# First attention: the heads' scale and norm one tile earlier, the last normalizers ahead of the third quarter's statistics

## The diff under test

In the loop over tiles `head_scale` of the quarter before goes from the fifth tile of a quarter to the fourth, and `head_norm` from the sixth to the fifth. The maximum `top(k - 3)` goes from the fourth to the sixth. In the tail the second half of the third quarter's statistics, which led the last normalizers, now stands behind the last heads' variance. `top(1)` goes from there to behind the last row variance, where half of the third quarter's maximum was. The two halves of that maximum are one again, at the place of the second half; `x_top` has four columns in place of five.

```diff
--- before.py
+++ after.py
@@ -467,14 +467,6 @@
                 step.link(dve.tensor_reduce(m.x_top[:, k:k + 1], m.XN[:, quarter(k), :].rearrange("p i f -> p (i f)"),
                                             AX, ALU.max, apply_absolute_value=True))
 
-            def half_top(k, half):
-
-                dve.wait_ge(sm.x_normed, QT * (k + 1))
-                rows = slice(QT * k + QT // 2 * half, QT * k + QT // 2 * (half + 1))
-                at = k if half == 0 else QUARTERS
-                step.link(dve.tensor_reduce(m.x_top[:, at:at + 1], m.XN[:, rows, :].rearrange("p i f -> p (i f)"),
-                                            AX, ALU.max, apply_absolute_value=True))
-
             def quantize_weights(at):
 
                 if at == 0:
@@ -509,20 +501,19 @@
                     if at == 2:
                         head_squares(k - 1)
                         head_variance(k - 1)
+                    if at == 3:
+                        head_scale(k - 1)
                     if at == 4:
-                        head_scale(k - 1)
-                    if at == 5:
                         head_norm(k - 1)
                     if at == 7:
                         next_statistics(k - 1, range(4))
-                    if at == 3 and k > 2:
+                    if at == 5 and k > 2:
                         top(k - 3)
             last = QUARTERS - 1
-            next_statistics(last - 1, range(4, QT))
             normalizers(last)
             head_squares(last)
             head_variance(last)
-            top(last - 2)
+            next_statistics(last - 1, range(4, QT))
             head_scale(last)
             head_norm(last)
             dve.wait_ge(sm.hidden, QUARTERS)
@@ -536,7 +527,7 @@
             dve.wait_ge(sm.row_stats, 2 * QUARTERS - 1)
             row_variance(dve, step, m, quarter(last))
             dve.sem_inc(sm.variance, 1)
-            half_top(last - 1, 0)
+            top(last - 2)
             root(QUARTERS + last)
             rows = quarter(last)
             step.link(dve.scalar_tensor_tensor(m.row_tmp2[:, rows], m.row_mean[:, rows], -1.0, m.row_rstd[:, rows], ALU.mult, ALU.mult))
@@ -544,7 +535,7 @@
             for i in range(QT * last + QT // 2, TILES):
                 ins = normalize(dve, m, m.XN[:, i, :], i)
             step.link(ins)
-            half_top(last - 1, 1)
+            top(last - 1)
             top(last)
 
         @block.tensor
@@ -1838,7 +1829,7 @@
         with ExitStack() as early:
             m.C = ctx.enter_context(nc.sbuf_tensor("C", [P, TILES, E], F32))
             m.XN = m.C
-            m.x_top = ctx.enter_context(nc.sbuf_tensor("x_top", [P, 5], F32))
+            m.x_top = ctx.enter_context(nc.sbuf_tensor("x_top", [P, 4], F32))
 
             with ExitStack() as l0:
                 m.scope = l0
```

## What the kernel has to compute

```python
def _layernorm(x, axis=-1, eps=1e-05):
    m = jnp.mean(x, axis=axis, keepdims=True)
    v = jnp.var(x, axis=axis, keepdims=True)
    return (x - m) / jnp.sqrt(v + eps)

# first attention (_L0_xattn_ref), 8 heads of 16, after the decay matrix D
    C = qk * D
    normalizer = jnp.maximum(jnp.abs(C.sum(-1, keepdims=True)), jnp.exp(-max_log_D))
    h = jnp.einsum('bhst,bhtd->bhsd', C / (normalizer + EPS), vh)
    mean = h.mean(-1, keepdims=True)
    var = ((h - mean) ** 2).mean(-1, keepdims=True)
    hn = (h - mean) / jnp.sqrt(var + LN_EPS)
    hn = hn * out_w.reshape(nh, dh)[None, :, None, :]

# x is 64 x 64 x 128
x = x + jnp.tanh(g_xattn[0]) * _L0_xattn_ref(_layernorm(x), ctx_1024, ctx_1024, ...)
x = x + jnp.tanh(g_ffn[0]) * _L0_ffn_ref(_layernorm(x), ...)   # quantizes its input by max(abs(.)) over all of it
...
```

## Baseline

| | |
|---|---|
| median of three runs | 312.19 us (311.41 to 313.08) |
| the profiled execution's own time | 312.75 us |
| its span on the slowest core | 309.7 us |
| spans of the 8 cores | 307.5 to 309.7 us |
| busy: PE, DVE, ACT, POOL | 231.6, 223.4, 167.1, 112.0 us |
| products of the loop (L422 x32) | 21.9 us busy, from 64.9 us; the last starts at 123.3 us |
| VectorE idle before L422, until ScalarE's L706 | 8.6 us in 10 waits |

### Its profile

How to read it: one execution, slowest core, us unless ns; L and a number is a source line. 1 busy time by engine, 2 the same in 40 slices (tenths; PEclk the granted TensorE clock), 3 DMA queues, 4 the chain that set the end, 5 groups by cost and what they waited for, 6 DMA issues and landing times. The chain is left out here.

```text
span 309.7 us, 5565 instructions; the slowest of 8 cores (307.5 to 309.7 us)
## 1 busy us (share of the span) xinstructions
PE 231.6 (75%) x1968; PEld 172.9 (56%) x1968; DVE 223.4 (72%) x541; ACT 167.1 (54%) x337; POOL 112.0 (36%) x152
## 2 busy tenths in 40 slices
PE   0499894579999999201676528789998369999996
PEld 0499892356777776200322105268797238888875
DVE  5699876976788788786399988662761364797782
ACT  2138792025565878542898639446271026866740
POOL 9784013310365863633855300096700000012211
PEclk9999999999999999955598855985997576999999
DMA  5889990400000000001469536200003100620001
GB/s 126 255 213 154 137 256 30 96 12 0 2 2 0 2 3 1 0 0 37 50 181 328 75 53 75 32 2 2 0 2 55 20 1 0 185 92 0 1 0 34
DMA packets 40663, 19.47 MB, mean 63 GB/s; under 512 B 28820, under 2 KB 37116, under 8 KB 40332
## 3 DMA queue, kind: packets, MB, share of 16 engines
q1 hardware_dynamic: 40156, 18.99, 28.6%
q10 hardware_dynamic: 480, 0.13, 0.2%
HBM read 17.99 MB, written 1.13 MB: 62 GB/s over the span
## 5 line engine op out<-in xcount | busy, mean ns | idle before, releaser
L602 PE MATMUL banks<-q_masked,k_pad 128*128 128x256 f32 x128 | 39.3, 435 | 0.0
L1581 POOL TENSOR_TENSOR KT<-KT,stage_xt 128x512 f32<-128x512 f32 x6 | 7.8, 1295 | 73.4 <-DVE stage_xt L1610 73.4
L706 ACT ACTIVATE decay<-banks 128x512 f32<-128x512 f32 x32 | 19.0, 597 | 25.7 <-PE banks L609 25.4
L422 DVE TENSOR_TENSOR c_t<-banks,decay 128x512 f32<-128x512 f32 x32 | 21.9, 689 | 10.1 <-ACT decay L706 8.6
L1659 ACT ACTIVATE W_raw<-banks,b_cols 128x512 f32<-128x512 f32 x32 | 21.1, 686 | 10.4 <-PE banks L1681 9.5
L602 PEld LDWEIGHTS banks<-q_masked,k_pad 128*128 128x128 f32 x128 | 24.1, 207 | 4.0 <-issue 0.3
L619 PEld LDWEIGHTS banks<-values,c_t 128*64 128x64 f32 x512 | 17.9, 140 | 14.1 <-DVE c_t L422 9.6
L254 POOL TENSOR_TENSOR values<-C,value_mean 64x1024 f32<-64x1024 f32 x8 | 15.5, 1936 | 28.3 <-DVE value_mean L327 27.7
L573 PE MATMUL banks<-gate_w,C 128*128 128x16 f32 x64 | 14.5, 372 | 12.1 <-DMA C<-in_ctx_t_dram 12.1
L619 PE MATMUL banks<-values,c_t 128*64 128x34 f32 x512 | 21.5, 229 | 0.6 <-DVE c_t L422 0.6
L573 PEld LDWEIGHTS banks<-gate_w,C 128*128 128x128 f32 x64 | 14.3, 332 | 12.2 <-issue 10.7
(11 more groups left out here) (336 smaller groups left out, 627.2 us busy)
## 6 DMA issues: line engine op xcount, KB each, us to landing
X<-in_x_dram SPq DMA_DIRECT2D x4, 512.0 KB, 9.4
C<-in_ctx_t_dram SPq DMA_DIRECT2D x4, 512.0 KB, 10.3
k_pad<-in_ctx_t_dram SPq DMA_DIRECT2D x4, 512.0 KB, 10.7
C<-in_ctx_v_dram SPq DMA_DIRECT2D x4, 512.0 KB, 8.9
W_raw<-in_W_dram SPq DMA_DIRECT2D x1, 2048.0 KB, 12.5
C<-weight_dram SPq DMA_DIRECT2D x2, 1024.0 KB, 7.6
pos_right<-pos_dram SPq DMA_DIRECT2D x12, 64.0 KB
CT<-in_ctx_t_dram SPq DMA_DIRECT2D x1, 256.0 KB, 3.7
```

The source lines that it names most:

```text
L422: dve.tensor_tensor(m.c_t[z][:, :], banks[n % SCORE_BANKS], m.decay[n % len(m.decay)][:, :], ALU.mult).then_inc(sm.weighed, 1)
L602: ins = pe.matmul(banks[n % SCORE_BANKS].rearrange("p (k c s) -> p k c s", k=MASKS, c=2)[:, :, c, :], m.k_pad[:, 2 * n + c].rearrange("p r ...
L706: act.activation(m.decay[n % len(m.decay)][:, :], banks[4 + n % 2], ACT.Exp).then_inc(sm.exped, 1)
```

## Forecast, written ahead of the run

The prediction took VectorE after the last tile's product, and what it releases on GpSimd and ScalarE, to set the end: 2.8 us for the later head scale plus 1.06 for maxima, 3.9 on 312.19, giving 316.1 us, between 314.6 and 317.4.

## Measured

New time over old: 1.0135, so slower.

The changed kernel takes 316.79 us (median of 4 runs, 315.49 to 317.34), the kernel before 312.63 us (median of 4, 311.41 to 314.22): ratio 1.0135, 95% interval 1.0098 to 1.0172. It is slower by 4.2 us.

A forecast was written before the change was run, and what follows sets the result against it.

The forecast's parts named there:

- The loop's scale and norm one tile earlier: In the loop, VectorE has slack, so it costs little; GpSimd's addition released about 1.3 us sooner removes most of 1.28 us wait.
- The moved maximum: In the loop, the first quarter's maximum, moved later, delays the last two products, about 0.3 us at the last sums.
- The normalizers start at 126.0 and end at 129.4, the statistics end at 130.3: In the tail on VectorE: normalizers start at 126.0 instead of 126.9; the four held back statistics end at 130.3 instead of 126.95.
- ScalarE's heads' root starts 3.66 us behind the statistics: In the tail, behind GpSimd's variance, a row root and four evictions: the root starts at 133.9 and ends at 134.4.
- The last head scale comes 2.8 us later, at 134.5: In the tail on VectorE, the last head scale moves from 131.74 to about 134.5, and the chain behind it is serial.
- Both engines hold the work up: In the tail, GpSimd's last numerators' scaling and ScalarE's last heads' root wait in order behind the third quarter's statistics; no separate size.
- The maxima add twice 0.53 us: Behind the last row variance and near the end, a whole maximum (1.22 us) replaces a half (0.69), 0.53 us each.
- the one that leaves the middle brings nothing: The whole maximum leaving the tail's middle stood in a wait for the root that is now longer; no gain counted.
- The sum: Whole kernel: 2.8 + 1.06 = 3.9 us on 312.19, since the next stage begins behind a barrier.
- The rival: In the tail, the last heads' root isn't held up, earlier normalizers and shorter wait stand alone: about 311.1 us; no separate chance.

## Afterwards

### Why the prediction was right

The forecast was 316.1 us, slower, because four statistics moved on VectorE hold up two other engines. Measured were 316.79 us: 4.2 us slower where 3.9 were forecast, inside the range of 314.6 to 317.4. In what follows the tail is the time from the end of the attention's last product on VectorE to `top_col`, the first operation behind the barrier.

The main cause of the measured outcome: the third quarter's second four statistics now stand behind the last quarter's normalizers, squares and variance, and the last heads' root on ScalarE and the last numerators' scaling on GpSimd stand behind those statistics in their engines' own order, though they don't need them. With the statistics put back ahead of the normalizers alone, the kernel took 311.59 us, and the tail 19.00 us instead of 23.60. With VectorE's order left as changed, and the root and the scaling moved ahead of the statistics' followers in ScalarE's and GpSimd's programs, the head norm ended 8.71 us behind the last product instead of 13.03. The root alone gave 1.13 of those 4.32 us (11.90), the scaling alone nothing (13.09): ScalarE was the nearer block and GpSimd stood close behind it. The whole maxima near the end add 1.00 us.

The Trainium skill, "PSUM — Partial Sum Buffer", section "Engine vs sequencer instructions", says that the queues of ScalarE, VectorE and GpSimdE are strict FIFO. The trace agrees: in the changed kernel the last heads' root had its input at 129.55 us and started at 134.23, right behind four evictions that don't concern it.

Step by step:

- *The loop's scale and norm one tile earlier cost little and take away most of VectorE's wait of 1.28 us.* Right. With the loop's part alone VectorE no longer waited there, the tail was 18.70 us instead of 19.79, and the kernel took 311.57 us, the time of the kernel before within its interval.
- *The moved maximum pushes the last two products back by about 0.3 us at the last sums.* About right, and a little small: counted from the start of the last exponential, the last sums are out after 3.80 us instead of 3.36, 0.44 later (medians over the cores).
- *The normalizers start at 126.0 and end at 129.4, the statistics end at 130.3.* Measured 126.05, 129.55 and 130.56.
- *ScalarE's heads' root starts 3.66 us behind the statistics, because GpSimd's variance, a row root and four evictions lie between.* Right: 3.67 us.
- *The last head scale comes 2.8 us later, at 134.5.* Right way, mis-sized by up to 0.4: 134.79 on the profiled cores, 3.05 later. Over all cores, counted from the last exponential, the head norm behind it ended 3.19 us later. Of the difference, 0.26 us is that the statistics end later than forecast.
- *Both engines hold the work up.* Right, though GpSimd's part didn't bind in the changed kernel: its scaling ended at 134.89 and the head norm came at 136.12.
- *The maxima add twice 0.53 us, and the one that leaves the middle brings nothing because it stood in a wait.* The first half is right: with the maxima alone put back the stretch from the head norm to the barrier took 9.50 us instead of 10.57, the head norm did not move, and the kernel took 315.45 us. The reason in the second half holds for the changed kernel only. In the kernel before, the root was out at 131.14 us, the maximum kept VectorE until 131.71, and the head scale started at 131.74, so the maximum held it up by some 0.6 us. Where the root comes early the move pays: with the statistics in front, the head norm ended 8.42 us behind the last product without that maximum and 9.19 with it. The sum was not hurt, because it set the late root against the head scale's time as it stood before.

So the tail adds up: 19.79 us before, less 1.09 for the loop, plus 3.90 for the statistics' place (22.60 with the maxima as before), plus 1.00 for the maxima, is 23.60. With the 0.44 us by which the last product ends later, that is 4.25 us beside the measured 4.2. The split depends on the order: with the maxima moved first they cost 0.30 and the statistics' place 4.60. The mean span of all cores over the runs shows the two losses and of the loop's gain only 0.1 us: 308.3 us before, 308.2 with the loop's part alone, 311.8 with the statistics moved as well, 312.9 in the changed kernel.

The rival, that ScalarE's root isn't held up and the kernel ends at about 311.1 us, did not happen, and its price was wrong too. With VectorE's order as changed and the root set free in ScalarE's program the kernel took 315.57 us, because GpSimd's scaling still stood behind the statistics; with both set free it took 315.62, and the tail was 21.12 us, still above the 19.79 of the kernel before. The rival's price left out GpSimd's queue and the 1.06 us that the whole maxima add near the end.

### What to carry to other kernels

- Before an instruction moves behind others, list who waits for it on each other engine, and then what stands behind those waits in their programs. An engine that works in order turns one late signal into a delay of all that follows, needed or not; here four statistics of 0.87 us in sum cost 3.90 us of tail, for work that they neither feed nor read.
- A gap's releaser in a profile is the last link. Follow the releaser's own idle time back until an engine is found that was busy: here ScalarE, then GpSimd, then VectorE itself.
- Work fills a wait for nothing only while the wait is there: the statistics had run while the last sums were still on their way, and behind the normalizers they stood in front of everything. A filler that is longer than its wait costs the rest of its length, as the maximum of 1.22 us did in the kernel before.

### What the runs showed of the hardware that was not expected

- The tail repeats to 0.04 us across 8 cores in every kernel (19.78 to 19.80 us before, 23.59 to 23.62 after), while the four times of the changed kernel spread over 1.85 us. A stretch bounded by engines' work can be compared far more finely than the whole time.
- GpSimd is slower beside some VectorE operations. Its last addition (L286, 512 columns) takes 1.76 us where it starts 0.05 us behind VectorE's addition of two SBUF operands, which takes 0.69 us. It takes 1.26 or 1.27 us where it starts after it, as with ScalarE's root moved ahead, alone or together with GpSimd's scaling; in the first of these statistics run beside it and do not slow it. With both moved, a refinement step of 0.20 us took 0.58 beside the same VectorE addition (132.55 to 133.24), and its like beside the statistics stayed at 0.20; with the root alone moved, a step of 0.23 us took 0.65 beside it. The forecasts of those two runs did not have the shorter addition. The Trainium skill, "SBUF — State Buffer", section "SBUF: two separate sides", says that VectorE and GpSimd share a port pair, held for a whole instruction, and that a VectorE operation with two SBUF inputs locks out a GpSimd operation that reads SBUF. The trace agrees: the 0.58 us step ends at 133.31, just behind VectorE's addition.
- TensorE's pause ahead of its first matmul behind `top_col` grew from 17.95 to 21.75 us, and no later stretch paid for it: 163.33 us from `top_col` to the issue of the last output before, 163.20 after.
